# Second layer norm inside the last two attention tiles, with half of their additions on VectorE

## The chip, the cores and the metric

The kernel runs on one core of a Trainium2 chip. The metric is the device time of one execution in microseconds, as the median of several runs.

## The reference, cut to what matters

Two layers work on x of shape (4, 128, 64, 64): 4 images, 128 channels, 4096 tokens each. The first is a transformer block, the second a convolution with a small state-space scan and a group norm, which the change does not touch. Of the first:

```python
x_ln = layernorm(transpose(x), ln1_w, ln1_b)          # over the 128 channels
q, k, v = split(x_ln @ qkv_w.T)                       # 4 heads of 32
attn = softmax(q k / sqrt(32)); out = attn v          # 4096 x 4096 for each head
x = x + out @ proj_w.T + proj_b
x_ln2 = layernorm(transpose(x), ln2_w, ln2_b)         # the second layer norm
x = x + gelu(x_ln2 @ fc1_w.T + fc1_b) @ fc2_w.T + fc2_b
# layernorm(x) = (x - mean) * rsqrt(mean((x - mean)^2) + 1e-5) * w + b
```

## The kernel before, in words

Each engine has its own instruction list, written out by hand, and the lists meet through counting semaphores only. An engine works strictly in its list's order, so an instruction that waits holds all behind it. The outer loop runs over the 4 images.

**Attention.** Channels lie on the partitions. For each of 4 heads the queries are cut into 8 chunks of 512 tokens, which makes 32 tiles (`NJ`), j = 0 to 31. The tile of head h and chunk i adds its head's part of the output to x's chunk i, so the last tile, 31, completes chunk 7, tile 30 chunk 6, and chunks 0 to 5 are complete before tile 30 begins. Keys are handled in 16 units (`UNITS`) of 256. For unit u TensorE makes the scores (L457, two matmuls) and ScalarE the exp of both (L917, 1024 columns) into one of 8 buffers `p32`. The softmax maxima for a tile are computed two tiles ahead by TensorE and VectorE (L447, L1157); tiles 30 and 31 have none to compute (`has_max` false), and VectorE is nearly idle there.

**The sums.** Units form groups of three (g = 0 to 4), and the last unit is a group by itself. GpSimd adds the first two units of a group (L1395) and then the third (L1399), and for the last unit its two halves (L1404). The result `acc` feeds the sum over keys: the weighted values come in 11 rounds (`pv_round`), each of three matmuls with the values (L472) and one with ones and `acc` (L475), side by side on TensorE. Rounds 2g and 2g + 1 belong to group g, and round 2g waits for its second addition through the semaphore `s_acc`. `acc` has three buffers; GpSimd's first addition waits until the rounds of three groups ago are done.

**Steps.** TensorE's list is in steps: step u of tile j holds the scores of unit u + 3 (three ahead, into the next tile at the end; they wait for exp u + 1), then a round (0 to 10 at steps 3, 4, 6, 7, 9, 10, 12, 13, 15 and steps 0, 1 of the next tile), and at step 11 the projection (L490) of the tile before. ScalarE puts five instructions on the previous tile's sums between its exps of units 4 to 8: a copy (L936), a logarithm (L927), three exps (L931). VectorE then scales the sums' output (L1180), and adds the projection to x (L1186).

**Second layer norm.** It begins when tile 31 is finished. For each of 8 chunks: mean by a matmul with 1/128 (L549), x - mean on VectorE (L1229), square on ScalarE (L946), mean of squares by a matmul (L556), logarithm and exp to get the inverse deviation on ScalarE (L952, L956), product on VectorE (L1239), weight and bias on GpSimd (L1413). The mean is three chunks ahead of the rest. Four PSUM banks hold means, four variances. Then ScalarE loads the table for Gelu.

**MLP.** fc1 (L574) of all chunks waits for the last logarithm of the norm, since it uses the same PSUM banks; Gelu is on ScalarE (L964), fc2 on TensorE (L583), the addition to x on VectorE. The second layer's first convolution is interleaved with it.

**Banks.** Maxima, the turned maxima and the projections go round three PSUM banks (4, 5, 7), in an order counted by `s_red`.

Of the kernel before, what the change touches and what calls it, by code (L numbers as in the profile page):

```python
# [39 lines left out]
TC = 512  # L40
# [6 lines left out]
AHEAD = 3  # L47
# [32 lines left out]
RING = ring_order()  # L80
RING_FIRST = 2 * TILES + 2
# [40 lines left out]
def build(nc, x_in, consts_in, raw_in, out, B):  # L122
# [7 lines left out]
    with ExitStack() as ctx:  # L130
# [49 lines left out]
        xc2, sq2, rstd2 = (take([NCH, TC]) for _ in range(3))  # L180
# [38 lines left out]
        s_st, s_p32, s_pair, s_acc, s_pv, s_oev = sems("st p32 pair acc pv oev")  # L219
# [23 lines left out]
        MEAN4, VAR4 = 0, 4  # L243
# [108 lines left out]
        def in_ring(b, j, what, real):  # L352

            p = RING.index(what)
            before = sum(real[:p - 2]) if p >= 3 else p - 2
            return RB3[p % 3], RING_START + b * RING_IMAGE + RING_FIRST + j * len(RING) + before
# [14 lines left out]
        def _(pe):  # L371
# [19 lines left out]
            with pe.Fori(0, B) as b:  # L391
# [70 lines left out]
                def pv_round(j, h, r):  # L462
# [5 lines left out]
                    if r % 2 == 0:  # L468
                        pe.wait_ge(s_acc, J * GROUPS_J + g + 1)
# [7 lines left out]
                    if r % 2 == 1 or tail:  # L477
                        mm.then_inc(s_pv, 1)

# [24 lines left out]
                def step(j, u, flags, late=None):  # L504
# [8 lines left out]
                    if u == 3 and has_next:  # L513
                        turn_max(J + 1, *in_ring(b, j, "turn", real))
# [8 lines left out]
                    if u == 11 and not first:  # L523
                        out_project(J - 1, *in_ring(b, j, "project", real))

                def attend(j, h, flags, behind):

                    for u in range(2, UNITS):
                        step(j, u, flags, (j, h, ROUND_AT[u]) if u in ROUND_AT else None)
                    for u in range(2):  # L530
                        late = (j, h, ROUND_AT[UNITS + u])
                        if behind is None:
                            pv_round(*late)
                        else:
                            step(j + 1, u, behind, late)
# [3 lines left out]
                tail = b * RING_IMAGE + RING_FIRST + NJ * len(RING)  # L539
                out_project(b * NJ + NJ - 1, RB3[0], tail + 1)  # L540


                pe.wait_ge(s_red, RING_START + (b + 1) * RING_IMAGE)
                L2 = L0 + NCH

                def mean2(i):
                    if i >= 4:
                        pe.wait_ge(s_xc, START + L2 + i - 3)
                    nc.tensor.matmul(ps[:, MEAN4 + i % 4, :], w("mean"), x[:, i * TC:i * TC + TC],  # L549
                                     start=True, stop=True).then_inc(s_mean, 1)  # L550

                def var2(i):
                    pe.wait_ge(s_sq, L2 + i + 1)
                    if i >= 4:
                        pe.wait_ge(s_ln, START + L2 + i - 3)
                    nc.tensor.matmul(ps[:, VAR4 + i % 4, :], w("mean"), sq2[:, i, :],  # L556
                                     start=True, stop=True).then_inc(s_var, 1)

                for i in range(AHEAD):
                    mean2(i)  # L560
                for i in range(NCH):
                    if i + AHEAD < NCH:
                        mean2(i + AHEAD)
                    var2(i)

                G0 = b * NCH

                def fc1(i):
# [3 lines left out]
                    pe.wait_ge(s_ln, START + L2 + NCH)  # L572
# [3 lines left out]
                fc1(0)  # L576

                def fc2(i):
# [6 lines left out]
                    mm.then_inc(s_fc2, 1)  # L585

# [176 lines left out]
                fc1(1)  # L763
# [97 lines left out]
        def _(act):  # L861
# [20 lines left out]
            with act.Fori(0, B) as b:  # L882
# [27 lines left out]
                def attend(j, first, has_next, has_max):  # L910
                    J = b * NJ + j
                    for u in range(UNITS):
# [5 lines left out]
                        if u in READ_SUMS and not first:  # L918
                            read_sums(J - 1, READ_SUMS.index(u) + 1)

# [21 lines left out]
                L2 = L0 + NCH  # L942

                def square2(i):
                    act.wait_ge(s_xc, START + L2 + i + 1)
                    nc.scalar.activation(sq2[:, i, :], xc2[:, i, :], ACT.Square).then_inc(s_sq, 1)  # L946

                for i in range(AHEAD):
                    square2(i)
                for i in range(NCH):  # L950
                    act.wait_ge(s_var, L2 + i + 1)
                    nc.scalar.activation(rstd2[:, i, :], ps[:, VAR4 + i % 4, :], ACT.Ln, bias=vec("eps")).then_inc(s_ln, 1)  # L952
                    if i + AHEAD < NCH:
                        square2(i + AHEAD)
                    act.wait_ge(s_ln, START + L2 + i + 1)
                    nc.scalar.activation(rstd2[:, i, :], rstd2[:, i, :], ACT.Exp, scale=-0.5).then_inc(s_rstd, 1)  # L956
# [140 lines left out]
        def _(dve):  # L1097
# [20 lines left out]
            with dve.Fori(0, B) as b:  # L1118
# [83 lines left out]
                def attend(j, first, has_next, has_max):  # L1202
                    J = b * NJ + j
                    real = ring_real(first, has_next, has_max)
                    bank = lambda what: RB3[RING.index(what) % 3]
# [15 lines left out]
                qchunks(dve, attend)  # L1221
                scale_sums(b * NJ + NJ - 1)
                add_heads(NJ - 1, b * NJ + NJ - 1, RB3[0], 3)
# [3 lines left out]
                def centre2(i):  # L1227
                    dve.wait_ge(s_mean, L2 + i + 1)
                    nc.vector.tensor_tensor(xc2[:, i, :], x[:, i * TC:i * TC + TC], ps[:, MEAN4 + i % 4, :],  # L1229
                                            ALU.subtract).then_inc(s_xc, 1)  # L1230

                for i in range(AHEAD):
                    centre2(i)
                for i in range(NCH):
                    if i + AHEAD < NCH:
                        centre2(i + AHEAD)
                    dve.wait_ge(s_rstd, L2 + i + 1)
                    dve.wait_ge(s_sq, L2 + i + 1)
                    nc.vector.tensor_tensor(xc2[:, i, :], xc2[:, i, :], rstd2[:, i, :], ALU.mult).then_inc(s_z, 1)  # L1239
# [119 lines left out]
        def _(pool):  # L1359
# [9 lines left out]
            with pool.Fori(0, B) as b:  # L1369
# [16 lines left out]
                def attend(j, first, has_next, has_max):  # L1386
# [3 lines left out]
                    for g in range(GROUPS_J - 1):  # L1390
# [6 lines left out]
                        pool.wait_ge(s_p32, J * UNITS + u + 3)  # L1397
                        pool.wait_ge(s_pair, J * (GROUPS_J - 1) + g + 1)
                        nc.gpsimd.tensor_tensor(acc[:, g % ACCS, :], acc[:, g % ACCS, :], p32[:, (u + 2) % NB, :],  # L1399
                                                ALU.add).then_inc(s_acc, 1)  # L1400
# [4 lines left out]
                                            p32[:, (UNITS - 1) % NB, TC:2 * TC], ALU.add).then_inc(s_acc, 1)  # L1405
                qchunks(pool, attend)
                weights(NJ - 1, b * NJ + NJ - 1)

                L2 = L0 + NCH
                for i in range(NCH):  # L1410
                    pool.wait_ge(s_z, L2 + i + 1)
                    pool.sem_inc(s_seen, 1)
                    nc.gpsimd.tensor_scalar(xln2[:, i * TC:i * TC + TC], xc2[:, i, :], vec("ln2_w"), vec("ln2_b"),  # L1413
                                            ALU.mult, ALU.add).then_inc(s_xln, 1)
# [173 lines left out]
```

## Time and profile before

| | us |
|---|---|
| median of 3 runs (6073.37 to 6082.53) | 6077.93 |
| the profiled execution | 6071.63 |
| its span in the profile | 6070.1 |
| TensorE busy | 5475.6 (90%) |
| GpSimd busy | 4926.8 (81%) |
| VectorE busy | 4604.7 (76%) |
| ScalarE busy | 3625.5 (60%) |
| mean granted TensorE clock | 0.949 |

Busy time is summed over the whole span, and stages differ. Engines are PE (TensorE matmul), PEld (its weight loads), DVE (VectorE), ACT (ScalarE), POOL (GpSimd). A matmul's end is modelled, so starts are the better measure of its pace. In image 0 tile 30 runs from about 934 us, tile 31 from about 959 us, and the second layer norm from about 995 us.

### The profile page before, as it was taken

What the parts mean: (1) busy time and instruction counts of PE and PEld (TensorE: products, weight loads), DVE (VectorE), ACT (ScalarE), POOL (GpSimd) and SP (SyncE); (2) the same over time, 40 slices, a digit from 0 to 9 for tenths busy, and PEclk for the clock granted to TensorE, in tenths of its full rate; (3) what the DMA queues carried; (4) which work ended last, traced back from release to release, by engine and by line L of the source; (5) the groups of instructions that cost most, each with busy time, mean ns of one, the idle gap of its engine ahead of it and who ended that gap; (6) DMA issues with size and microseconds to landing.
All of it is one profiled execution on the core that took longest, in us unless ns stands there. A gap on an engine that the chain in (4) does not pass through costs nothing.

```text
span 6070.1 us, 107977 instructions
## 1 busy us (share of the span) xinstructions
PE 5475.6 (90%) x30032; PEld 2133.0 (35%) x30032; DVE 4604.7 (76%) x6380; ACT 3625.5 (60%) x4222; POOL 4926.8 (81%) x2397
## 2 busy tenths in 40 slices
PE   7999998887799999888779999988878999998886
PEld 2222223455222222345522222235542222222554
DVE  6888882898688888288768888828876888882897
ACT  4676766454466666644446666664544767675454
POOL 4999995798499999579849999958984999994898
PEclk8999999898899999989889999998988999999898
DMA  3000000000300000000030000000003000000000
GB/s 71 0 0 0 0 0 1 1 0 0 70 0 0 0 0 0 1 1 0 0 70 0 0 0 0 0 1 1 0 4 67 0 0 0 0 0 1 1 0 14
DMA packets 34769, 46.75 MB, mean 8 GB/s; under 512 B 5664, under 2 KB 30368, under 8 KB 34464
## 3 DMA queue, kind: packets, MB, share of 16 engines
q1 hardware_dynamic: 34592, 44.47, 3.3%
q8 instruction: 102, 1.67, 0.1%
q14 instruction: 75, 0.61, 0.0%
HBM read 10.63 MB, written 8.39 MB: 3 GB/s over the span
## 4 chain that ended last, share of the span: by engine, by line
PE 70%; DVE 13%; issue 10%; ACT 4%; POOL 2%; DMA 1%; DVEq 0%; SPq 0%; ACTq 0%; POOLq 0%
PE ps L472 20%; PE ps L447 16%; PE ps L457 14%; PE ps L674 3%; DVE arena L1263 3%; PE ps L711 3%; DVE arena L1287 3%; PE ps L598 3%; DVE arena L1157 3%; PE ps L490 2%; ACT ps L1018 1%; PE ps L628 1%; DVE ps L1278 1%; PE ps L574 1%; PE ps L641 1%
## 5 line engine op out<-in xcount | busy, mean ns | idle before, releaser
L1157 DVE TENSOR_REDUCE arena<-ps 128x1 f32<-128x512 f32 x3840 | 2478.9, 687 | 543.3 <-PE ps L447 541.0
L917 ACT ACTIVATE arena<-ps 128x1024 f32<-128x1024 f32 x2048 | 2081.0, 1024 | 1082.6 <-PE ps L457 1047.8
L1395 POOL TENSOR_TENSOR arena<-arena 128x1024 f32<-128x1024 f32 x640 | 1509.3, 2358 | 315.4 <-ACT arena L917 212.7
L1399 POOL TENSOR_TENSOR arena<-arena 128x1024 f32<-128x1024 f32 x640 | 1550.1, 2422 | 50.1
L472 PE MATMUL ps<-arena 128*32 128x512 f32 x8192 | 1492.2, 606 | 38.5 <-POOL arena L1399 38.5
L475 PE MATMUL ps<-arena,cst 128*32 128x512 f32 x2816 | 1474.5, 606 | 0.0
L447 PE MATMUL ps<-arena 96*128 (+1 forms) x3840 | 1386.5, 385 | 23.6 <-DVEq L1176 21.3
L457 PE MATMUL ps<-arena 98*128 (+1 forms) x4096 | 1231.1, 383 | 8.7 <-ACT arena L917 5.1
L1437 POOL TENSOR_TENSOR arena<-arena 128x1024 f32<-128x1024 f32 x440 | 837.0, 1924 | 199.0 <-DVE ps L1278 191.9
L447 PEld LDWEIGHTS ps<-arena 96*128 (+1 forms) x3840 | 369.7, 96 | 1449.8 <-issue 588.0
L1018 ACT ACTIVATE ps<-ps 128x1024 f32<-128x1024 f32 x448 | 431.2, 1006 | 683.5 <-PE ps L674 683.2
L457 PEld LDWEIGHTS ps<-arena 98*128 (+1 forms) x4096 | 383.7, 98 | 504.5 <-issue 213.8
L1263 DVE TENSOR_TENSOR arena<-arena,ps 128x1024 f32<-128x1024 f32 x448 | 522.6, 1214 | 22.8 <-PE ps L711 11.8
L674 PE MATMUL ps<-negA,arena 32*128 32x512 f32 x1792 | 295.9, 733 | 268.0 <-DVE arena L1287 250.6
L1443 POOL TENSOR_TENSOR arena<-arena 128x1024 f32<-128x1024 f32 x220 | 522.6, 2375 | 15.1
L1278 DVE TENSOR_TENSOR ps<-ps,arena 128x1024 f32<-128x1024 f32 x384 | 453.4, 1226 | 88.8 <-ACT ps L1018 78.3
L1287 DVE TENSOR_TENSOR arena<-ps,arena 128x1024 f32<-128x1024 f32 x384 | 450.5, 1215 | 0.0
L711 PE MATMUL ps<-arena,cst 128*128 128x256 f32 (+2 forms) x1664 | 419.6, 397 | 0.0
L472 PEld LDWEIGHTS ps<-arena 128*32 128x32 f32 x8192 | 213.3, 108 | 586.3 <-issue 526.1
L711 PEld LDWEIGHTS ps<-arena,cst 128*128 128x128 f32 x1664 | 280.1, 198 | 129.8 <-issue 109.6
L598 PE MATMUL ps<-x,cst 128*128 (+1 forms) x576 | 289.9, 652 | 0.0
L931 ACT ACTIVATE arena<-arena 32x512 f32<-32x512 f32 x384 | 238.6, 621 | 6.4
(129 smaller groups left out, 4737.3 us busy)
## 6 DMA issues: line engine op xcount, KB each, us to landing
arena<-arena SPq DMA_DIRECT2D x192, 128.0 KB, 3.6
x<-x_in SPq DMA_DIRECT2D x16, 512.0 KB, 7.5
out<-arena SPq DMA_DIRECT2D x16, 512.0 KB, 6.9
arena<-arena SPq DMA_DIRECT2D x256, 1.0 KB
cst<-consts_in SPq DMA_DIRECT2D x1, 2000.5 KB, 7.9
arena<-raw_in SPq DMA_DIRECT2D x1, 192.0 KB, 8.0
```

The source lines that it names most:

```text
L447: nc.tensor.matmul(ps[:, bank, :], qst[0:96, ds(j * TC + m // NCH * 128, 128)], kst[0:96, ds(head + m % NCH * TC, TC)], start=True, stop=T ...
L457: mm = nc.tensor.matmul(ps[:, ST + 2 * (u % 2) + t, :], kst[0:98, ds(head + (2 * u + t) * 128, 128)], qst[0:98, ds(j * TC, TC)], start=Tru ...
L472: nc.tensor.matmul(ps[32 * t:32 * t + 32, OB, :], v_block(h, k), p32[:, k // 2 % NB, TC * (k % 2):TC * (k % 2) + TC], start=(r == 0), stop ...
L475: mm = nc.tensor.matmul(ps[96:128, OB, :], w("ones"), acc[:, g % ACCS, TC * (r % 2):TC * (r % 2) + TC], start=(r == 0), stop=tail)
L711: mm = nc.tensor.matmul(to.rearrange("p (s q e) -> p s q e", s=k, q=RB), w("ident"), of, start=False, stop=(n == FOLDED - 1 and ts != (2, ...
L917: nc.scalar.activation(p32[:, u % NB, :], src, ACT.Exp, scale=SCALE).then_inc(s_p32, 1)
L1157: nc.vector.tensor_reduce(mx[:, m:m + 1], ps[:, bank, :], AX.X, ALU.max).then_inc(s_red, 1)
L1263: nc.vector.tensor_tensor(rows_n_e(states(t, par, pair)), over_n(us[:, par, :], t, pair), over_e(ps[:, BB, :], t, pair), ALU.mult).then_in ...
L1287: nc.vector.tensor_tensor(to, decay(pair), to, ALU.add).then_inc(s_add, 1)
L1395: nc.gpsimd.tensor_tensor(acc[:, g % ACCS, :], p32[:, u % NB, :], p32[:, (u + 1) % NB, :], ALU.add).then_inc(s_pair, 1)
L1399: nc.gpsimd.tensor_tensor(acc[:, g % ACCS, :], acc[:, g % ACCS, :], p32[:, (u + 2) % NB, :], ALU.add).then_inc(s_acc, 1)
L1437: nc.gpsimd.tensor_tensor(of, of, over_e(csb[:, par, :], t, pair), ALU.mult).then_inc(s_hc, 1)
```

## The change

The second layer norm of chunks 0 to 5 moves into the tiles: chunks 0, 1, 2 into tile 30 and 3, 4, 5 into tile 31, each part behind a given unit or step. Chunk 6 straddles the end of tile 31, and chunk 7 follows it. The square moves from ScalarE to VectorE, the weight and bias from GpSimd to VectorE. One PSUM bank holds the mean (4), one the variance (7), and turned maxima and projections use bank 5 in these tiles. In tiles 30 and 31 VectorE, not GpSimd, makes the second addition of each group; TensorE waits there for a new semaphore `s_acc2`. fc1 of chunks 0 and 1 stands ahead of tile 31's projection and waits for the last exp of the attention instead of the last logarithm of the norm. Tiles 0 to 29 and everything behind fc1 of chunk 1 keep their order.

```diff
+MEAN_AT = {1: 0, 5: 1, 9: 2}
+VAR_AT = {3: 0, 7: 1, 11: 2}
+LN_AT = {6: 0, 10: 1, 14: 2}
+EXP_AT = {7: 0, 11: 1, 15: 2}
+CENTRE_AT = {3: 0, 7: 1, 11: 2}
+SCALE_AT = {7: 0, 11: 1, 15: 2}
+ADD_AT = {3 * g + 2: g for g in range(GROUPS_J - 1)}
+        def norm_chunk(j, at, u):
+            return 3 * (j - (NJ - 2)) + at[u] if isinstance(j, int) and j >= NJ - 2 and u in at else None
...
 TensorE
+                    if r % 2 == 0 and g < GROUPS_J - 1 and isinstance(j, int) and j >= NJ - 2:
+                        pe.wait_ge(s_acc2, (2 * b + j - (NJ - 2)) * (GROUPS_J - 1) + g + 1)
+                    elif r % 2 == 0:
                         pe.wait_ge(s_acc, J * GROUPS_J + g + 1)
+                def mean2(i):
+                    if i < 6:
+                        pe.wait_ge(s_red, ring_of(NJ - 2 + i // 3))
+                    else:
+                        pe.wait_ge(s_red, ring_of(NJ - 1) + 2 if i == 6 else RING_START + (b + 1) * RING_IMAGE)
+                    if i:
+                        pe.wait_ge(s_xc, START + L2 + i)
+                    nc.tensor.matmul(ps[:, MEAN2, :], w("mean"), x[:, i * TC:i * TC + TC], ...
+                def var2(i):
+                    pe.wait_ge(s_sq, L2 + i + 1)
+                    pe.wait_ge(s_ln, START + L2 + i)
+                    nc.tensor.matmul(ps[:, VAR2, :], w("mean"), sq2[:, i % 4, :], ...
 at the end of each step
+                    if norm_chunk(j, MEAN_AT, u) is not None:
+                        mean2(norm_chunk(j, MEAN_AT, u))
+                    if norm_chunk(j, VAR_AT, u) is not None:
+                        var2(norm_chunk(j, VAR_AT, u))
+                    if u == 13 and isinstance(j, int) and j == NJ - 1:
+                        mean2(6)
 after tile 31's steps, between its rounds 9 and 10
+                                var2(6)
 behind the tiles (the old loop of means and variances goes)
+                fc1(0)
+                fc1(1)
+                out_project(b * NJ + NJ - 1, LONE, ...)
+                mean2(7)
+                var2(7)
 ScalarE, behind exp u
+                        if norm_chunk(j, LN_AT, u) is not None:
+                            log_variance2(norm_chunk(j, LN_AT, u))
+                        if norm_chunk(j, EXP_AT, u) is not None:
+                            deviation2(norm_chunk(j, EXP_AT, u))
 behind the tiles
+                log_variance2(6)
+                deviation2(6)
                 for u in range(1, len(READ_SUMS) + 1):
                     read_sums(b * NJ + NJ - 1, u)
+                log_variance2(7)
+                deviation2(7)
 VectorE, in the loop over u
+                        if not has_max and u in ADD_AT:
+                            add_to_group(j, J, ADD_AT[u])
-                        if u == 3 and has_next:
+                        if u == 3 + 2 * (not has_max) and has_next:
                             max_rows(J + 1, bank("turn"))
-                        if u == 11 and not first:
+                        if u == 11 + 2 * (not has_max) and not first:
                             add_heads(j - 1, J - 1, bank("project"), 2)
+                        if norm_chunk(j, CENTRE_AT, u) is not None:
+                            centre2(norm_chunk(j, CENTRE_AT, u))
+                        if norm_chunk(j, SCALE_AT, u) is not None:
+                            scaled2(norm_chunk(j, SCALE_AT, u))
+                def add_to_group(j, J, g):
+                    dve.wait_ge(s_p32, J * UNITS + 3 * g + 3)
+                    dve.wait_ge(s_pair, J * (GROUPS_J - 1) + g + 1)
+                    nc.vector.tensor_tensor(acc[:, g % ACCS, :], acc[:, g % ACCS, :], p32[:, (3 * g + 2) % NB, :],
+                                            ALU.add).then_inc(s_acc2, 1)
                 def centre2(i):
                     dve.wait_ge(s_mean, L2 + i + 1)
...                                                    # x - mean into xc2
+                    nc.vector.tensor_tensor(sq2[:, i % 4, :], xc2[:, i, :], xc2[:, i, :], ALU.mult).then_inc(s_sq, 1)
+                def scaled2(i):
...                                                    # xc2 * rstd2 into xc2
+                    nc.vector.tensor_scalar(xln2[:, i * TC:i * TC + TC], xc2[:, i, :], vec("ln2_w"), vec("ln2_b"),
+                                            ALU.mult, ALU.add).then_inc(s_xln, 1)
                 qchunks(dve, attend)
+                centre2(6)
+                scaled2(6)
                 scale_sums(b * NJ + NJ - 1)
+                add_heads(NJ - 1, b * NJ + NJ - 1, LONE, 3)
+                centre2(7)
+                scaled2(7)
 GpSimd
-                        pool.wait_ge(s_p32, J * UNITS + u + 3)
-                        pool.wait_ge(s_pair, J * (GROUPS_J - 1) + g + 1)
-                        nc.gpsimd.tensor_tensor(acc[:, g % ACCS, :], acc[:, g % ACCS, :], p32[:, (u + 2) % NB, :],
-                                                ALU.add).then_inc(s_acc, 1)
+                        if has_max:
...                                                    # the same four lines
```

## Rows read from the trace of the kernel before

**Rows 1.** Busy time of each engine by stretches of image 0 (us, instructions), granted clock.

```profile
933.90:959.20 25.30, 21.71 (x131) 4.41 (x130) 4.22 (x8) 19.58 (x22) 24.81 (x11) 1.00 0.00 1
959.20:984.30 25.10, 18.14 (x114) 4.00 (x114) 3.28 (x2) 15.96 (x18) 24.71 (x13) 1.00 0.01 1
...
988.30:1001.30 13.00, 8.04 (x9) 3.02 (x10) 3.25 (x5) 4.34 (x7) 0.00 (x0) 0.61 0.00 0
...
1008.60:1017.60 9.00, 4.14 (x9) 1.16 (x7) 4.79 (x7) 7.37 (x13) 3.06 (x5) 1.00 0.01 2
1017.60:1022.40 4.80, 4.75 (x7) 2.01 (x8) 0.86 (x2) 3.40 (x6) 2.72 (x3) 0.64 0.00 0
```

**Rows 2.** Waits in 933.9 to 988.3 us: total us, times, longest.

```profile
PE ps L472 <- POOL arena L1399: 9.6, 9, 2.8
```

**Rows 3.** Timeline of both tiles, image 0: start us, us, engine, line, what.

```profile
934.92 0.61 PE L457 MATMUL ps<-arena 98*128 98x512 f16 x2
...
951.67 1.02 PE L490 MATMUL ps<-arena 96*128 96x512 f32 x2
...
952.83 0.75 DVE L1186 SCALAR_TENSOR_TENSOR x<-ps,cst,x 128x512 f32<-128x512 f32 x1 [6.39 <-PE ps L490]
...
959.20 0.60 PE L457 MATMUL ps<-arena 98*128 98x512 f16 x2
...
959.73 0.63 PE L472 MATMUL ps<-arena 128*32 128x512 f32 x3
...
961.27 0.62 PE L472 MATMUL ps<-arena 128*32 128x512 f32 x2
...
961.45 1.02 ACT L917 ACTIVATE arena<-ps 128x1024 f32<-128x1024 f32 x1 [0.59 <-PE ps L457]
...
983.75 0.79 PE L472 MATMUL ps<-arena 128*32 128x512 f32 x3 [2.82 <-POOL arena L1399]
```

**Rows 4.** Timeline of the second layer norm, image 0: variance, mean, logarithm.

```profile
1001.75 1.02 PE L556 MATMUL ps<-arena,cst 128*128 128x512 f32 x2
...
1002.61 1.02 PE L549 MATMUL ps<-x,cst 128*128 128x512 f32 x2
...
1002.81 0.69 ACT L952 ACTIVATE arena<-ps,cst 128x512 f32<-128x512 f32 x1 [0.60 <-PE ps L556]
```

**Rows 5.** One VectorE line (ns min/median/max), then VectorE among GpSimd's additions, image 0.

```profile
L1354 DVE TENSOR_TENSOR arena<-arena,x x16: 1217/1219/1226, 1521.8 to 6065.0; 128x1024 f32<-128x1024 f32 x16
...
958.11 1.28 POOL L1404 TENSOR_TENSOR arena<-arena 128x512 f32<-128x512 f32 x1
...
969.08 2.38 POOL L1395 TENSOR_TENSOR arena<-arena 128x1024 f32<-128x1024 f32 x1
...
969.47 2.53 DVE L1180 TENSOR_TENSOR arena<-arena 96x512 f32<-96x512 f32 x1 [15.90 <-ACT arena L931]
...
971.53 2.67 POOL L1399 TENSOR_TENSOR arena<-arena 128x1024 f32<-128x1024 f32 x1
```

**Rows 6.** Timeline from the copy of the sums to the first Gelu, image 0.

```profile
988.28 0.60 ACT L936 ACTIVATE arena<-ps 128x512 f32<-128x512 f32 x1 [8.53 <-PE ps L475]
...
991.53 0.69 DVE L1180 TENSOR_TENSOR arena<-arena 96x512 f32<-96x512 f32 x1 [12.39 <-ACT arena L931]
...
992.35 2.07 PE L490 MATMUL ps<-arena 96*128 96x512 f32 x2 [4.11 <-DVE arena L1180]
...
1015.16 0.63 ACT L956 ACTIVATE arena<-arena 128x512 f32<-128x512 f32 x1
...
1018.28 1.28 ACT L957 ACT_TABLE_LOAD   x1
1019.58 0.69 ACT L964 ACTIVATE arena<-ps,cst 128x512 f32<-128x512 f32 x1
```

**Rows 7.** The same copy and first Gelu in image 2.

```profile
4015.72 0.60 ACT L936 ACTIVATE arena<-ps 128x512 f32<-128x512 f32 x1 [6.84 <-PE ps L475]
...
4047.11 0.69 ACT L964 ACTIVATE arena<-ps,cst 128x512 f32<-128x512 f32 x1
```

More of the change, by code:

```diff
@@ L46 @@
 LAG = 3
-AHEAD = 3
 NB = 8
@@ L179, in build @@
         xln2, hid = take([N]), take([4, TC])
-        xc2, sq2, rstd2 = (take([NCH, TC]) for _ in range(3))
+        used[0] = 2 * N
+        xc2, rstd2 = take([NCH, TC]), take([4, TC])
+        used[0] = 4 * N
+        sq2 = take([4, TC])
         used[0] = 0
@@ L217, in build @@
         s_sm, s_red, s_cneg, s_ct, s_chi, s_clo, s_cdma = sems("sm red cneg ct chi clo cdma")
-        s_st, s_p32, s_pair, s_acc, s_pv, s_oev = sems("st p32 pair acc pv oev")
+        s_st, s_p32, s_pair, s_acc, s_acc2, s_pv, s_oev = sems("st p32 pair acc acc2 pv oev")
         s_lns, s_rcp, s_on, s_pcur, s_proj = sems("lns rcp on pcur proj")
@@ L242, in build @@
         FC1, FC2 = 0, 4
-        MEAN4, VAR4 = 0, 4
+        MEAN2, VAR2 = 4, 7
+        LONE = 5
         YB, BB = 4, 5
@@ L350, in qchunks, with ring_bank, in_ring @@
             body(NJ - 1, False, False, False)
-        def in_ring(b, j, what, real):
+        def ring_bank(what, has_max):
+            return RB3[RING.index(what) % 3] if has_max else LONE
+        def norm_chunk(j, at, u):
+            return 3 * (j - (NJ - 2)) + at[u] if isinstance(j, int) and j >= NJ - 2 and u in at else None
+        def in_ring(b, j, what, real, has_max=True):
             p = RING.index(what)
             before = sum(real[:p - 2]) if p >= 3 else p - 2
-            return RB3[p % 3], RING_START + b * RING_IMAGE + RING_FIRST + j * len(RING) + before
+            return ring_bank(what, has_max), RING_START + b * RING_IMAGE + RING_FIRST + j * len(RING) + before
         def heads(eng, body):
@@ L478, in pv_round @@
                         mm.then_inc(s_pv, 1)
+                L2 = L0 + NCH
+                ring_of = lambda j: RING_START + b * RING_IMAGE + RING_FIRST + j * len(RING)
+                def mean2(i):
[5 more added lines that the diff above has]
+                        pe.wait_ge(s_xc, START + L2 + i)
+                    nc.tensor.matmul(ps[:, MEAN2, :], w("mean"), x[:, i * TC:i * TC + TC],
+                                     start=True, stop=True).then_inc(s_mean, 1)
+                def var2(i):
+                    pe.wait_ge(s_sq, L2 + i + 1)
+                    pe.wait_ge(s_ln, START + L2 + i)
+                    nc.tensor.matmul(ps[:, VAR2, :], w("mean"), sq2[:, i % 4, :],
+                                     start=True, stop=True).then_inc(s_var, 1)
                 def turn_max(J, bank, free):
@@ L538, in _ @@
                 heads(pe, attend)
[L539 to L564, printed above, removed]
                 G0 = b * NCH
@@ L1204, in attend @@
                     real = ring_real(first, has_next, has_max)
-                    bank = lambda what: RB3[RING.index(what) % 3]
+                    bank = lambda what: ring_bank(what, has_max)
                     if has_next:
@@ L1404, in attend @@
                     nc.gpsimd.tensor_tensor(acc[:, (GROUPS_J - 1) % ACCS, 0:TC], p32[:, (UNITS - 1) % NB, 0:TC],
-                                            p32[:, (UNITS - 1) % NB, TC:2 * TC], ALU.add).then_inc(s_acc, 1)
+                                            p32[:, (UNITS - 1) % NB, TC:2 * TC],
+                                            ALU.add).then_inc(s_acc, 1 if has_max else GROUPS_J)
                 qchunks(pool, attend)
                 weights(NJ - 1, b * NJ + NJ - 1)
[L1409 to L1414, printed above, removed]
                 M0 = b * NM
```

55 lines of the change are left out of this document (26 added, 29 removed).

## The prediction

> **What bounds the kernel now.** I read first the share of each engine in equal stretches around the place of the change, then the waits, then the order of instructions there. TensorE bounds most of an image, but not here. In the last two attention tiles of image 0, TensorE is busy 21.71 us of 25.30 and 18.14 us of 25.10 while GpSimd is busy 24.81 and 24.71 [rows 1]: GpSimd sets the pace, and the waits say so, the weighted-value rounds waiting for its second addition [rows 2]. from step 0 of tile 30 to step 0 of tile 31 it is 959.20 - 934.92 = 24.3 us, from there to the copy of the sums 988.28 - 959.20 = 29.1 us [rows 3, 6]. Behind that copy comes a stretch that no engine fills: the copy starts at 988.28 and the first Gelu at 1019.58, 31.3 us [rows 6]; in image 2 it is 4047.11 - 4015.72 = 31.4 us [rows 7]. It holds the end of the attention, the whole second layer norm and a table load. The reader is to see one engine too busy for 53 us and then none busy for 31 us; the change touches both.
>
> **What a step costs TensorE.** A pair of scores and a round come every 961.27 - 959.73 = 1.54 us when nothing holds them; an fp32 matmul of 512 columns adds 0.86 us (1002.61 - 1001.75), a projection as much, and its result is in the next engine's hands 1.06 us after its start (1002.81 - 1001.75) [rows 3, 4]. An exp takes ScalarE 1.02 us [rows 3].
>
> **Part 1: seven means and seven variances go into the tiles.** Of these 14 matmuls the last variance stands behind the tiles' last additions, so 13 lie in the two tiles: 13 x 0.86 = 11.2 us. TensorE has 50.40 - 39.85 = 10.55 us idle in the two tiles [rows 1]. If every gap could be filled the tiles would grow by 0.6 us. They were 0.6 us from being bound by TensorE with this load, so taking additions off GpSimd buys no shorter tile; it makes room for the matmuls.
>
> **Part 2: the second addition on VectorE.** GpSimd's addition takes 2.38 us; on VectorE the nearest row, two SBUF inputs of 1024 columns, has a median of 1.219 us [rows 5]. Ten per image move. A group of three units then needs 2.4 + 1.25 = 3.7 us in series, against 3 x 1.6 = 4.8 us between groups: alone it no longer bounds. But the two engines take turns on something. A VectorE multiply of two SBUF operands, 0.69 us when GpSimd is quiet (at 991.53), took 2.53 us at 969.47, when GpSimd's addition ran until 971.46: it ended 0.54 us after that; and the GpSimd addition behind it took 2.67 where the one ahead took 2.38 us [rows 5, 6]. So a VectorE instruction with two SBUF inputs waits for the running GpSimd instruction, and the other way round. The additions, squares and scalings that are new on VectorE are all of this kind. By full durations the turns of a tile sum to 5 x 2.38 + 1.28 (the half addition) + 5 x 1.22 + 0.69 + 3 x (0.69 + 0.69 + 0.7) = 26.2 us [rows 5], near the tile's own 25 to 27: not an idle resource.
>
> The Trainium skill (SBUF — State Buffer, Who interferes with whom) says the shared port pair is an exclusive lock held for a whole instruction; the trace agrees, with the 2.53 us above. Its page Perfetto Trace Analysis, Optimizing Scalar/DVE Operations, warns that moving work between VectorE and GpSimd "might not help" for this reason. By that warning the tiles would be bound by the turns; worked out from the rows that is the 26.2 us, 1 us over what TensorE needs, and such waits are in rivals D and E.
>
> **Walking the queues.** I put the steps one behind another with these durations, t = 0 at step 0 of tile 30, exps 1.02 us, each released by its scores and by its place behind the logarithms and roots in ScalarE's queue. Mean 0 starts at 2.9 and arrives at 3.95; centring ends at 4.65; the square then finds GpSimd's addition of group 1 (3.3 to 5.7) and ends at 6.2, when TensorE had wanted it at 6.0: 0.25 us. Chunk 1's square meets group 2's addition (9.45 to 11.8), ends at 12.35, wanted at 13.1: nothing. The addition of group 2, behind two scaling instructions of chunk 0 in VectorE's queue, ends at 14.75, wanted at 14.9: just nothing. Around group 3 it goes wrong: GpSimd's addition of 14.15 waits for VectorE until 14.75 and ends at 17.0, so the scaling of the sums and VectorE's addition slip to 18.75, GpSimd's group 4 gets the port next (18.75 to 21.0), and the square of chunk 2, ready at 19.45, ends at 21.55, wanted at 19.7: 1.9 us. Behind the waiting variance stand the scores of unit 15 and every later round, and ScalarE's last exp waits for them. The tile ends at 27.5 instead of 24.3. Tile 31 repeats it, loses 0.55 us more at the variance of chunk 6 and 0.5 us because the logarithm and root of chunk 6 stand ahead of the copy of the sums: copy at 30.35 instead of 29.1. **Tiles: +3.2 + 1.25 = +4.5 us an image**; bounds +0.6 (all gaps filled) and +9 (seven squares each wait a whole addition, 7 x 2.38 = 16.7, half of it hidden by the rounds between mean and variance, and the 0.6).
>
> **Part 3: what is left behind the tiles.** From the copy: 3.25 to the scaling of the sums, 0.69 for it, 0.13 + 1.16 for the projection at full clock (951.67 to 952.83), 0.75 to add it, 1.1 mean 7, 1.45 centring and square, 1.1 variance 7, 1.3 logarithm and root, 1.3 table load: 12.2 us [rows 3, 4, 6]. GpSimd is quiet then, so no turns; the last scaling, by VectorE, lies beside the table load. fc1 of chunks 0 and 1 now stands in front of the projection: 4 x 0.86 = 3.4 us against the 4.1 us the projection waits anyway, so nothing. 31.3 - 12.2 = 19.1 us saved. Of the clock the rows show: granted 0.61 (most of it at the lower level, 1.2 of 2.4 GHz) in 988.3 to 1001.3, after TensorE had waited 2.8 us and then stood still, and 1.00 in 1008.6 to 1017.6, where it was busy 4.14 us of 9.0 [rows 1, 3]. The new tail is about as thin as the latter, then idle for 4 us: I take 1 us for a matmul or two at half clock. Bounds: 0, and 6.0 us if all of it runs at half (the projection at 992.35 took 2.07 where 1.02 is full clock, so 3 x 1.05, and 6.9 us instead of 4.1 for fc1). **Tail: -18.1 us.**
>
> The last scaling, on VectorE with per-partition scalars, has no row of this shape: between nothing and the 1.22 us of twice the columns, I take 0.7 from the nearest, the 0.69 us multiply; it is off the path. The Trainium skill (VectorE: DVE Perf Modes, The perf-mode tier table) has fp32 tensor_scalar from SBUF at two elements a cycle; that would make it an estimated 0.4 us and the turns of a tile 25.3 us.
>
> **Part 4: the MLP.** Both Gelus of chunk 0 find their fc1 ready, where the second waited before; the half clock before (0.64 in 1017.6 to 1022.4 [rows 1]) fell on fc1 and now falls on fc2 and fc1 of chunk 2. I take 0, between -1.5 and +2. The squares leave ScalarE for VectorE; ScalarE was busy 19.58 of 25.3 us [rows 1] and gains 3 x 1.3 us: not a bound. Steady tiles are not changed.
>
> **Sum.** +4.5 - 18.1 = -13.6 us an image, -54 us for four. The profiled execution took 6071.63 us (span 6070.1), so 6017; it lies 6.3 us under the median 6077.93, and the prediction for the median is 6078 - 54 = 6024 us.
>
> **Rivals.**
> A, the forecast: 6024.
> B, the port waits hide, since GpSimd has half its work left: tiles +0.6, so -17.5 x 4 = -70: 6008. For it: GpSimd falls to about 14 us busy a tile. Against: the walk shows the port passing to GpSimd just ahead of a square.
> C, half clock in the tail: 5 us an image more, -34: 6044. For it: every image shows a half-clock stretch here before; against: the sparse stretch at 1.00.
> D, slower. Each chunk runs mean, VectorE, variance, logarithm in ScalarE's queue, and the exps behind the logarithm hold the scores. If each of six chunks costs a whole GpSimd addition, an exp and a logarithm, 2.38 + 1.02 + 0.69 = 4.1 us, the tiles grow by 25 us: 0.6 + 24.6 - 18.1 = +7 an image, 6106. It decides from 17.5 / 6 = 2.9 us a chunk. Against: scores run three units ahead and the walk finds 0.7 us a chunk.
> E, the work is only shifted: the tiles grow by about what the tail loses, 6078, if a chunk costs near 2.9 us.
>
> **How the numbers follow.** A 60% (its own range 6008 to 6042), B 14%, C 16%, E 6%, D 4%. Within 0.2% (12 us) is about what cannot be told from no change: faster 0.90, same 0.06, slower 0.04. Range 6000 to 6058: below, B with both Gelus' 1.5 us; above, C with the tiles' upper bound.
>
> **What would show it.** Copy to first Gelu near 13 us instead of 31.3; step 0 to step 0 near 27 instead of 24.3; GpSimd near 14 us busy a tile; additions on VectorE at 1.22 us, some stretched to 2 or 3; TensorE waiting for VectorE's square at the third chunk's variance. Wrong: tiles over 32 us (D or E), a copy-to-Gelu of 18 us at half clock (C), or any change in the tiles with maxima.

## The result and the profile after

The changed kernel takes 6026.26 us (median of 4 runs, 6023.14 to 6031.81); the kernel before, run beside it, takes 6076.45 us (4 runs, 6073.37 to 6082.53). The ratio is 0.9917, its 95% interval 0.9900 to 0.9934: faster by 0.8%. The forecast was 6024 us. Run again in a later comparison the changed kernel took 6031.97 us (6 runs), ratio 0.9933 (0.9916 to 0.9950).

The total came out nearer to the forecast than the change itself did, so it is split first. In each profiled execution I measured four stretches of every image: from the image's first exp to the copy of the last tile's sums (all tiles), from that copy to the first Gelu, from there to the scan's first exp (the MLP), and start and scan (identical code in every version; some 16 us behind the last image are left out). Averages over the four images, in us, to about 0.1; the last column is the sum over four:

```
kernel                       tiles   to Gelu    MLP     sum    start+scan, x4
before                       882.2      31.2   48.0   961.4    2208.5
after                        889.3      14.0   48.3   951.6    2200.1
after, again (c1)            889.4      13.7   48.3   951.4    2218.8
e1 additions alone           873.3      30.5   48.0   951.8    2220.8
e1 again (c2)                873.2      30.5   48.1   951.8    2205.2
e2 norm alone                894.9      13.1   48.1   956.1    2216.8
e3 GpSimd held               886.5      13.4   48.1   948.0    2221.0
e4 square on ScalarE         885.9      13.0   48.3   947.2    2220.4
e5 tail kept busy            889.3      12.6   46.1   948.0    2204.8
e6 half-width statistics     887.7      12.9   48.0   948.6    2220.4
e7 e4 and e5                 885.6      12.6   46.1   944.3    2212.9
e8 e4 and e6                 884.7      13.5   48.0   946.2    2219.4
e9 fc1 later                 889.9      15.2   46.6   951.7    2211.4
```

The change itself is worth 961.4 - 951.6 = 9.8 us an image, 39 us for four, where 13.6 and 54 were forecast. The spans of the two profiled executions differ by 6070.1 - 6022.6 = 47.5 us; 8.4 us of that is start and scan, which the change doesn't touch and which scatter by some 20 us from execution to execution.

The windows of after, as in [rows 1] (busy us and instructions of TensorE, its weight loads, VectorE, ScalarE, GpSimd; then the granted clock): tile 30 and tile 31 to the copy in image 0, tile 31 to the copy in image 1, and the two stretches behind the copy.

```profile
932.61:960.70 28.09, 25.89 (x138) 6.64 (x135) 22.06 (x23) 21.50 (x27) 13.12 (x7) 1.00 0.00 1
960.70:993.07 32.37, 30.05 (x149) 7.66 (x146) 22.37 (x21) 21.10 (x27) 14.03 (x7) 0.95 0.00 1
2465.63:2496.93 31.30, 28.50 (x149) 7.51 (x146) 22.28 (x21) 21.13 (x28) 14.03 (x7) 1.00 0.00 1
993.10:1006.60 13.50, 7.62 (x14) 2.24 (x12) 5.27 (x8) 5.64 (x9) 0.00 (x0) 0.81 0.00 1
1006.60:1012.80 6.20, 4.86 (x7) 2.16 (x8) 0.77 (x2) 2.51 (x6) 0.00 (x0) 0.59 0.00 0
```

Image 0's tile 31 has a granted clock of 0.95 and takes 1.1 us longer than image 1's, which ran at full clock throughout.

GpSimd falls from 24.81 and 24.71 us [rows 1] to 13.12 and 14.03, and TensorE is now busy 25.89 us of 28.09. The wait for GpSimd's second addition, 9.6 us in all [rows 2], has gone. What TensorE waits for instead (total us, times, longest, 932.6 to 993 us):

```profile
PE ps L516 <- DVE arena L1272: 4.5, 4, 1.9
```

The timeline of after between the two step 0s (as [rows 3]; L475 scores, L1444 GpSimd's first addition, L1260 VectorE's second, L1267 centring, L1272 square, L516 variance, L1279 weight and bias):

```profile
932.61 0.60 PE L475 MATMUL ps<-arena 98*128 98x512 f16 x2
...
945.93 0.55 DVE L1279 TENSOR_SCALAR arena<-arena,cst 128x512 f32<-128x512 f32 x1
...
947.52 2.86 DVE L1208 TENSOR_TENSOR arena<-arena 96x512 f32<-96x512 f32 x1
...
951.44 0.67 DVE L1267 TENSOR_TENSOR arena<-x,ps 128x512 f32<-128x512 f32 x1
951.74 2.34 POOL L1444 TENSOR_TENSOR arena<-arena 128x1024 f32<-128x1024 f32 x1 [1.91 <-ACT arena L941]
952.15 2.48 DVE L1272 TENSOR_TENSOR arena<-arena 128x512 f32<-128x512 f32 x1
954.68 1.13 PE L516 MATMUL ps<-arena,cst 128*128 128x512 f32 x2 [1.86 <-DVE arena L1272]
956.39 1.22 DVE L1260 TENSOR_TENSOR arena<-arena 128x1024 f32<-128x1024 f32 x1
960.67 0.61 PE L475 MATMUL ps<-arena 98*128 98x512 f16 x2
```

The square of chunk 2 starts 0.41 us after GpSimd's addition and ends 954.63 - 954.08 = 0.55 us after it; the variance behind it on TensorE waits 1.86 us. The same 1.86 us stands in each of the four images, in both tiles.

Behind the tiles, image 0 (as [rows 6]; L529 projection, L510 mean 7, L955 and L959 logarithm and root, L985 table load, L992 Gelu, L602 fc2):

```profile
993.07 0.58 ACT L976 ACTIVATE arena<-ps 128x512 f32<-128x512 f32 x1
...
996.30 0.69 DVE L1208 TENSOR_TENSOR arena<-arena 96x512 f32<-96x512 f32 x1 [1.83 <-ACT arena L971]
997.11 1.12 PE L529 MATMUL ps<-arena 96*128 96x512 f32 x2 [0.72 <-DVE arena L1208]
999.23 1.12 PE L510 MATMUL ps<-x,cst 128*128 128x512 f32 x2 [0.99 <-DVE x L1214]
1001.85 2.08 PE L516 MATMUL ps<-arena,cst 128*128 128x512 f32 x2 [1.50 <-DVE arena L1272]
1003.96 0.69 ACT L955 ACTIVATE arena<-ps,cst 128x512 f32<-128x512 f32 x1 [7.70 <-PE ps L516]
1005.33 1.28 ACT L985 ACT_TABLE_LOAD   x1
1006.62 2.42 ACT L992 ACTIVATE arena<-ps,cst 128x512 f32<-128x512 f32 x4
1007.94 3.78 PE L602 MATMUL ps<-arena,cst 128*128 128x512 f32 x4 [4.02 <-ACT arena L992]
```

From the copy to the Gelu it is 13.55 us, where [rows 6] have 31.3. In image 2 (as [rows 7]) it is 14.3:

```profile
3995.32 0.58 ACT L976 ACTIVATE arena<-ps 128x512 f32<-128x512 f32 x1
4008.28 1.28 ACT L985 ACT_TABLE_LOAD   x1
4009.58 2.42 ACT L992 ACTIVATE arena<-ps,cst 128x512 f32<-128x512 f32 x4
```

### The profile page after: what moved, and what is told of

Its sections match the earlier page's. It is cut to its first block and busy times, and to the rows that moved or that the text cites. A ratio compares the mean times of both kernels' runs of the same rounds, so it can differ in the third digit from the quotient of the medians.

```text
span 6022.6 us, 107969 instructions
## 1 busy us (share of the span) xinstructions
PE 5475.8 (91%) x30032; PEld 2138.1 (36%) x30032; DVE 4727.8 (79%) x6484; ACT 3602.9 (60%) x4190; POOL 4807.0 (80%) x2325
## 5 line engine op out<-in xcount | busy, mean ns | idle before, releaser
L1444 POOL TENSOR_TENSOR arena<-arena 128x1024 f32<-128x1024 f32 x640 | 1510.9, 2361 | 399.1 <-ACT arena L941 296.1
L475 PE MATMUL ps<-arena 98*128 (+1 forms) x4096 | 1231.0, 383 | 4.6 <-DMA arena<-arena 3.2
L475 PEld LDWEIGHTS ps<-arena 98*128 (+1 forms) x4096 | 386.8, 98 | 493.8 <-issue 221.9
L1312 DVE TENSOR_TENSOR arena<-arena,ps 128x1024 f32<-128x1024 f32 x448 | 522.9, 1216 | 27.9 <-PE ps L666 17.2
```

Source lines behind the costliest of these rows:

```text
L475: mm = nc.tensor.matmul(ps[:, ST + 2 * (u % 2) + t, :], kst[0:98, ds(head + (2 * u + t) * 128, 128)], qst[0:98, ds(j * TC, TC)], start=Tru ...
L1312: nc.vector.tensor_tensor(rows_n_e(states(t, par, pair)), over_n(us[:, par, :], t, pair), over_e(ps[:, BB, :], t, pair), ALU.mult).then_in ...
L1444: nc.gpsimd.tensor_tensor(acc[:, g % ACCS, :], p32[:, u % NB, :], p32[:, (u + 1) % NB, :], ALU.add).then_inc(s_pair, 1)
```

## The experiments

Diffs are against the changed kernel, save where they name the kernel before. A ratio is to the kernel before in runs of the same comparison: 6073.57 us for e1 to e4 (9 runs), 6075.28 for c1, c2, e5 and e6 (11 runs), 6076.51 for e7 to e9 (11 runs).

### What each half of the change is worth

**e1**, only the additions move; the layer norm stays behind the attention.

```diff
 the kernel before
+                        if not has_max and u in ADD_AT:
+                            add_to_group(j, J, ADD_AT[u])     # VectorE, waits and all as in the change
...                                                    # turned maxima and addition to x two units later, as in the change
-                        pool.wait_ge(s_p32, J * UNITS + u + 3)   ...
+                        if has_max:                               # GpSimd's second addition
```

> The kernel before with only the second additions of tiles 30 and 31 moved to VectorE; the norm stays behind the tiles. Theory T (TensorE is next behind GpSimd): a tile costs TensorE 11 x 1.54 + 5 x 0.43 + 0.86 = 20 us, so step 0 to step 0 falls from 24.3 to 20 to 21 us, step 0 of tile 31 to the copy from 29.1 to about 22, the tail keeps 31.3: about -11 us an image, 6032 us. Rival P (turns at the shared port bind): each VectorE addition waits for a GpSimd one, tiles not under 23 us, at most -5 an image, 6056 us or more. Rival N (moving work between the two buys nothing): 6076.

6041.43 us (5 runs), ratio 0.9942 (0.9928 to 0.9955). The tiles shrink by 8.9 us an image and the tail by 0.7. The window from step 0 of tile 30 to step 0 of tile 31:

```profile
935.50:957.10 21.60, 20.48 (x123) 4.24 (x121) 8.24 (x11) 18.26 (x21) 13.47 (x8) 1.00 0.00 1
```

21.6 us in place of 24.3, with TensorE busy 20.48: the tile is now bound by TensorE. The forecast's sentence that fewer additions on GpSimd buy no shorter tile doesn't hold.

**e2**, only the norm moves; GpSimd keeps both additions.

```diff
-                        if not has_max and u in ADD_AT:
-                            add_to_group(j, J, ADD_AT[u])     # VectorE
-                        if has_max:
+                        if True:                                  # GpSimd's second addition
```

> The changed kernel with GpSimd making all additions again; the norm stays in the tiles. Theory T (GpSimd sets the pace and each new two-input VectorE instruction delays it by about 0.45 us): tiles of 25.5 + 10 x 0.45 = 30 us and about 35 us to the copy, the tail 14: 4.5 us an image over the changed kernel, 6044 us. Rival (the norm fits into the gaps, the additions did not matter): as the changed kernel, 6026 us, or below it.

6053.15 us (5 runs), ratio 0.9960 (0.9947 to 0.9974): tiles +12.7 us an image, tail -18.1. Two thirds of what the tail saves is lost in the tiles. A window in tile 31:

```profile
962.00:992.00 30.00, 25.46 (x123) 6.48 (x122) 20.49 (x12) 20.22 (x26) 27.15 (x12) 0.94 0.00 1
```

GpSimd is busy 27.15 us of 30.00 and sets the pace still. Five of its ten additions there take 2.68 to 2.82 us, the other five 2.36 to 2.43 (the median of all second additions is 2.36): some are stretched by the turns with VectorE, not all. With the norm in the tiles, moving the additions is worth 894.9 - 889.3 = 5.6 us there, so the additions help with the norm as without it.

**c1 and c2**, the change and e1 again, side by side, the kernels unaltered, to weigh the two against each other.

> The changed kernel once more, beside the additions alone on the same chip. By stretches of its first profile, tiles and tail together are only 2 us an execution shorter than with the additions alone (889.3 + 14.0 against 873.4 + 30.5 us an image), yet the medians differ by 15 us; the rest lies at the start of images (408.6 against 418.9 us in sum) and in the scans (1791.5 against 1801.9), which both kernels have alike. If that was chance: within 5 us of the additions alone. If it belongs to the kernel: 15 us below it again, 6026 us, with the same stretches short.

> Additions alone, repeated. If the 15 us over the changed kernel were chance: 6030 to 6035 us and within 5 us of it. If they belong to the kernel: 6041 us again.

6031.97 us (0.9933, 0.9916 to 0.9950) and 6032.16 us (0.9934, 0.9915 to 0.9952), 6 runs each: no difference; the 15 us between their first medians did not come back. The stretches say the same, 951.4 and 951.8 us an image. On top of the moved additions the moved norm costs 889.4 - 873.2 = 16.2 us in the tiles and saves 30.5 - 13.7 = 16.8 us behind them. The whole gain of the change is had by its additions alone. The norm's move, which alone is worth 961.4 - 956.1 = 5.3 us an image (e2), adds nothing once the additions have moved.

### Who makes the variance of the third chunk wait

**e3**, GpSimd's addition of the fourth group waits until VectorE's square of that chunk is made.

```diff
                         pool.wait_ge(s_pv, ...)                   # GpSimd's first addition
+                        if not has_max and g == GROUPS_J - 2:
+                            pool.wait_ge(s_sq, L0 + NCH + 3 * (j - (NJ - 2)) + 3)
```

> The changed kernel with one more wait: in tiles 30 and 31 GpSimd's first addition of group 4 waits for the square of the third chunk. Theory T (the square takes 2.48 us because that addition has the port, and TensorE waits 1.86 us for it): the square falls to 0.69 us, the wait of 1.86 us at the third variance goes, -3.7 us an image, 6011 us. Rival Q (the square is late because of what stands ahead of it in VectorE's queue): the wait stays, 6026 us. Rival R (the held addition is late for its round): TensorE waits at round 8 instead, 6020 to 6035 us.

6030.75 us (5 runs), ratio 0.9923 (0.9909 to 0.9936). Tiles -2.8 us an image against after. The timeline (here L1272 is the square, L1446 GpSimd's addition):

```profile
952.36 0.69 DVE L1272 TENSOR_TENSOR arena<-arena 128x512 f32<-128x512 f32 x1
...
953.11 1.13 PE L516 MATMUL ps<-arena,cst 128*128 128x512 f32 x2
953.23 2.65 POOL L1446 TENSOR_TENSOR arena<-arena 128x1024 f32<-128x1024 f32 x1 [3.19 <-DVE arena L1272]
...
953.69 2.48 DVE L1279 TENSOR_SCALAR arena<-arena,cst 128x512 f32<-128x512 f32 x1
...
958.55 0.63 PE L492 MATMUL ps<-arena 128*32 128x512 f32 x3 [0.38 <-DVE arena L1260]
```

The square takes 0.69 us in both tiles of all four images, and the variance waits 0.06 to 0.08 us for it instead of 1.86. Part comes back: the weight-and-bias instruction now meets GpSimd (2.48 us instead of 0.55), and a later round waits 0.38 us for VectorE's addition. The median doesn't show the gain clear of scatter: 6011 us was expected, and the interval of its ratio overlaps the changed kernel's. In the profiled execution start and scan took 2221.0 us, 20.9 us more than in after's.

**e4**, the square of the third chunk of each tile goes to ScalarE, ahead of exp 14.

```diff
 ScalarE
+                        if u == 14 and isinstance(j, int) and j >= NJ - 2:
+                            square2(3 * (j - (NJ - 2)) + 2)
 VectorE, centre2
+                    if i in (2, 5):
+                        return                                    # its square is ScalarE's
```

> The changed kernel with the square of the third chunk of each tile on ScalarE, ahead of exp 14. Theory T: ScalarE takes no turn at the port, the square is done 0.7 us after the centring instead of 2.5 us, the wait of 1.86 us at the third variance all but goes, -3.6 us an image, 6012 us. Rival Q (VectorE's queue): 6026 us. Rival S (ScalarE's exp 14 is 0.7 us late and the scores behind it wait): half of the gain, 6019 us.

6021.41 us (4 runs), ratio 0.9906 (0.9891 to 0.9921). Tiles -3.4 us an image, of 2 x 1.86; in tile 31 the waits for the squares of chunks 3 and 6 grow from 0.46 to 0.72 us and from 0.47 to 1.50. GpSimd keeps its place and VectorE its other work, and the third chunk's wait has gone. With e3, where VectorE's queue stayed as it was, this shows that it was the turn with GpSimd that held the square. As in e3, the medians' intervals overlap the changed kernel's (6012 us was expected), and the gain is read from the stretches.

Not all of it is the wait alone. From tile 29's copy to tile 31's, images at full clock take 28.06 + 28.11 = 56.17 us in after and 26.20 + 27.30 = 53.50 in e4: 2.7 us. The rest is half clock: in after, c1, e5 and e9, which all have the 1.86 us wait, 11 of 16 images have a granted clock of 0.94 in one or both of the two tiles and take 1.1 to 1.6 us longer in such a tile; in e3, e4, e7 and e8 none of 16 has.

### What the half clock costs

**e5**, six spare matmuls into an unused bank keep TensorE busy behind the tiles.

```diff
 TensorE, behind the tiles
+                def fill(n):
+                    for _ in range(n):
+                        nc.tensor.matmul(ps[:, OB, :], w("mean"), x[:, 0:TC], start=True, stop=True)
+                fill(1)                                           # behind the projection
                 mean2(7)
+                fill(1)
                 var2(7)
+                fill(4)
```

> The changed kernel with six spare matmuls, whose results nobody reads, in TensorE's gaps of the tail: one behind the projection, one behind mean 7, four behind variance 7. Theory C (the tail's half clock costs what it seems): variance 7 takes 1.1 instead of 2.08 us, the fc2 and fc1 behind it run at full clock, about -1 us from copy to Gelu and -1.5 us behind it, -10 us in all. Rival G (ScalarE's Gelus set the pace there): -1 us an image, -4 us. Rival W (the spare matmuls stand in the way): slower than the changed kernel.

6014.42 us (6 runs), ratio 0.9902 (0.9884 to 0.9919). Copy to Gelu 12.6 us for 14.0, the MLP 46.1 for 48.3: -3.6 us an image. The window of the tail, and its last variance (here L1279 is the square):

```profile
995.00:1008.00 13.00, 11.51 (x26) 4.31 (x24) 5.29 (x8) 6.08 (x10) 0.00 (x0) 1.00 0.00 1
```

```profile
1003.75 1.13 PE L516 MATMUL ps<-arena,cst 128*128 128x512 f32 x2 [0.65 <-DVE arena L1279]
```

The granted clock is 1.00 where after has 0.81 and 0.59, and the variance takes 1.13 us instead of 2.08. The last image of c1 shows it without spare matmuls: its variance 7 happens to take 1.12 us, and copy to Gelu is 12.6 us. Rival C's mechanism is at work in the changed kernel at 3.6 us an image. But C spoke of the stretch from copy to Gelu, and there it is 1.4 us, where the forecast took 1 and C 5 us more; the other 2.2 us lie behind the Gelu.

### Does TensorE's own work bound the tiles

**e6**, means and variances of six chunks read and make 256 of 512 columns, and their readers repeat the half; half of the statistics are left out.

```diff
+                    wide = TC // 2 if i < 6 else TC
-                    nc.tensor.matmul(ps[:, VAR2, :], w("mean"), sq2[:, i % 4, :],
+                    nc.tensor.matmul(ps[:, VAR2, 0:wide], w("mean"), sq2[:, i % 4, 0:wide],
 and so the mean; centre2 and log_variance2 read the half twice
```

> The changed kernel with the mean and the variance of chunks 0 to 5 taken over the first 256 of 512 columns only and used for both halves (it leaves out half of these statistics), so that twelve matmuls cost TensorE 0.43 instead of 0.86 us; all instructions and waits of the other engines stay. Theory T (with the norm in them the tiles are bound by TensorE): first exp to copy falls by 12 x 0.43 = 5.2 us, less where the square is waited for, so 4 to 5 us an image, -18 us. Rival P (the turns at the port bind the tiles): under 1.5 us an image, within 6 us of the changed kernel.

6031.15 us (6 runs), ratio 0.9928 (0.9909 to 0.9946). Tiles -1.6 us an image (885.9, 888.3, 890.8, 885.7 by image, two of them with a stretch at half clock), of 12 x 0.43 = 5.2 us of matmul taken out. The two undisturbed images lie 2.9 us under the 888.7 of after's. Part of the rest came back as waits for squares, 6.6 us an image in place of 5.0; chunk 2 in image 2 (L1280 the square, L518 the variance):

```profile
3960.98 2.12 DVE L1280 TENSOR_TENSOR arena<-arena 128x512 f32<-128x512 f32 x1
...
3963.16 0.70 PE L518 MATMUL ps<-arena,cst 128*128 128x256 f32 x2 [2.15 <-DVE arena L1280]
```

**e8**, the edits of e4 and e6 together.

> The half-width statistics of chunks 0 to 5 (half of these statistics left out) together with the third chunk's square on ScalarE. With VectorE's square there, 5.2 us less work on TensorE had shortened first exp to copy by 1.6 us on average. Theory B (both bound the tiles in turn: TensorE's work and, at the third variance, the turn at the port; with the port's wait gone TensorE's saving comes through): 885.8 - 4 to 5 = 881 to 882 us from first exp to copy. Rival P (port turns of the other squares and of the additions take the saving): 884 us or more.

6019.02 us, ratio 0.9903 (0.9887 to 0.9919). Tiles 884.7 us, only 1.2 less than e4. The third chunk's variance waits 0.65 us here, by the profile for ScalarE (L959), which now makes the square, and all waits of the statistics sum to 4.7 us an image, where e4 has 2.6. Halving the statistics buys little even with most of the known wait gone; TensorE's work isn't the only bound. Other port turns and queues stand close behind; which of them binds then is open.

### Order in the tail, and the best version

**e9**, fc1 of chunks 0 and 1 goes behind the last variance.

```diff
-                fc1(0)
-                fc1(1)
                 out_project(b * NJ + NJ - 1, LONE, ...)
                 mean2(7)
                 var2(7)
+                fc1(0)
+                fc1(1)
```

> The changed kernel with fc1 of chunks 0 and 1 behind variance 7 again instead of ahead of the last projection. The prediction put their place ahead of it at no cost. Theory: there it costs nothing, and behind the variance it costs 3 us an image, since TensorE then has only 2.7 us until the first Gelu and is at half clock; the projection starts no earlier than now: 6043 us. Rival (the place does not matter, TensorE is idle in both): as the changed kernel, 6031 us.

6030.33 us, ratio 0.9921 (0.9907 to 0.9935). Copy to Gelu 15.2, MLP 46.6: 61.8 together, where after has 62.3 and its repeat 62.0. In sum the place of fc1 doesn't matter; what I expected of it fell. It only moves the half clock: from copy to Gelu the granted clock is 0.59 to 0.67 by image (after 0.72 to 0.81), in the MLP 0.99 to 1.00 (after 0.93 to 0.95).

**e7**, the edits of e4 and e5 together.

> Both gains together: the third chunk's square on ScalarE (first exp to copy 885.8 instead of 889.4 us) and the six spare matmuls in the tail (copy to the scan's first exp 58.7 instead of 62.2 us). Theory: they lie in different stretches, so they add: 7 us an image under the changed kernel, about 6004 us, 885.8 + 12.6 + 46.1 us in these stretches. Rival: the tail begins at another state of the clock and one of the two is lost, 6014 us.

6009.14 us (4 runs), ratio 0.9886 (0.9869 to 0.9902), the lowest median of all; the interval overlaps those of e5 and e8, and the stretches set it apart. The gains add: tiles 885.6, tail 12.6, MLP 46.1, which is 7.3 us an image less than after.

A kernel with the additions alone and spare matmuls in its tail was not run. That tail has a granted clock of 0.79 to 0.84 too, so how much of the 951.8 - 944.3 = 7.5 us between e1 and e7 needs the norm inside the tiles is open.

## Why the prediction was right, step by step

- **GpSimd sets the pace of the two tiles: right.** With nothing but its additions moved (e1), the tiles lose 8.9 us.
- **Additions and squares at 1.22 and 0.69 us, stretched by turns: right.** The port's turn does what the walk said, at the place and size it said: variances of chunks 2 and 5 held 1.86 us (walk: 1.85), those of chunks 0 and 3 0.34 and 0.46 us (0.25), chunks 1 and 4 not at all; e3 and e4 take the 1.86 us away. The last scaling took 0.55 us (0.7 taken), off the path.
- **Tiles +4.5 us: mis-sized, +7.1 measured.** Tile 30 took 28.06 us (27.5 expected, 24.3 before), tile 31 to the copy 32.4 (30.35, 29.1 before). But both figures of tile 31 are of image 0 and hold half clock (0.95 and 0.94). At full clock, step 0 of tile 31 to the copy is 31.30 us in after (image 1) and 27.38 before (image 2):

```profile
959.20:988.28 29.08, 22.07 (x132) 4.86 (x128) 3.28 (x2) 15.96 (x18) 25.57 (x14) 0.94 0.00 1
3988.34:4015.72 27.38, 20.37 (x132) 4.52 (x128) 3.28 (x2) 15.94 (x19) 25.57 (x14) 1.00 0.00 1
```

  Both rows are the kernel before, images 0 and 2. Like for like the two tiles grew by 3.8 + 3.9 = 7.7 us, 3.2 more than the forecast's 4.5. The largest part is the base: the walk ran at full clock and its 30.35 was set against the 29.1 of image 0, 1.7 us too long. The second is TensorE's own work in tile 31: 31.30 = 28.50 busy + 0.46 + 1.86 + 0.47 of waits for squares. These waits are the walk's, 2.8 us for 0.25 + 1.85 + 0.55. Of the 28.50, 0.38 is fc1, running while the copy is late (the walk's 0.5), so the rest is 28.1, where the walk had 30.35 - 0.25 - 1.85 - 0.55 - 0.5 = 27.2. Over the 20.37 before, eight matmuls (means and variances 3 to 6) cost 0.97 us each, not 0.86; one between two rounds starts 1.06 us ahead of the next (2494.51 to 2495.57). In tile 30 they cost the 0.86, and there the forecast is short by 0.6 us.
- **The lower bound of +0.6 us: too low.** All 14 matmuls lie ahead of the copy and not 13, and at their measured cost, with fc1's 0.4 us and the 10.6 us that TensorE is idle before, the tiles would grow by 2.7 us with every gap filled. With 5.0 us of waits that is the 7.7. The range's upper end is also off by its own terms: C with the tiles' upper bound makes -4.1 x 4, so 6062 and not 6058.
- **Tail -18.1 us: right, -17.2 measured.** In image 0 the steps are 3.23 us to the scaling, 0.81 to the projection, 1.23 to its addition, 0.89 to the mean, 1.15, 1.47 to the variance, 2.11 for it at half clock, 1.37, 1.29: 13.55 us against 12.2 + 1. The 1 us taken for the clock is the variance's 2.08 instead of 1.13; images 1 and 2 take 14.3 us each in all.
- **MLP 0: right (+0.3), but two things cancel in it.** The granted clock of this stretch is 0.98 before and 0.93 to 0.95 in after; fc1 of two chunks went out of it, and more half clock came in. At 1.00 (e5) it takes 2.2 us less.
- **"Taking additions off GpSimd buys no shorter tile; it makes room for the matmuls": half of a truth.** Alone the additions bring 9.6 us an image, as much as everything together, and with the norm in place they bring 956.1 - 951.6 = 4.5 us (e2 against after). The sum was right to count both, but it credits the gain to the norm's tail, when that is paid for by 16 us of longer tiles. The Trainium skill (Perfetto Trace Analysis, Optimizing Scalar/DVE Operations) warns that such a move "might not help"; for the additions it did help. In e1 the turns of a tile sum, by the forecast's way of counting without the norm, to 5 x 2.38 + 1.28 + 5 x 1.22 + 0.69 = 20.0 us, no more than TensorE's 20.5, and the tile takes 21.6; what bears the warning out is the 1.86 us, once the norm's squares take turns too.
- **Rivals.** B (port waits hidden) is refuted by the 1.86 us. C has the right mechanism but not its size: the tail took 14.0 us and not 18, and 1.4 us of that is half clock by e5. D and E needed 2.9 us a chunk; the waits are (0.34 + 1.86 + 0.46 + 1.86 + 0.47) / 7 = 0.7 us a chunk, though E's idea of a shift is true of the norm's move once the additions have moved.
- **The total.** -39 us was done by the change; 6078 - 39 = 6039. That 6026 was measured first and 6032 later is scatter; in the first profiled pair 8.4 us of it lie in start and scan. The repeat has 6032, 43 us under its neighbour. By the split, 6024 was met with 8 to 15 us of luck (6032 and 6039).

## What to carry to other kernels

Price each half of a combined change by itself: here a forecast of the pair came out near, and one half brought all of it. Where an engine is full after the change, add up its busy time from the window that ends where the next stage starts, and then add the waits, with base and walk at the same granted clock. When VectorE and GpSimd share a stage, look for the instruction of VectorE on which TensorE waits and move that one (to ScalarE: -3.4 us an image in the tiles), and keep TensorE fed through a thin tail (six spare matmuls: -3.6 us).

## What the hardware showed unexpectedly

- VectorE's fp32 instruction with one SBUF tile and two per-partition scalars (L1279) takes turns with GpSimd as well: 0.55 us alone, 2.48 us when GpSimd's addition has started before it (e3), and GpSimd's small copy (L1433) took 0.28 us where VectorE was quiet, 0.75 in after behind VectorE's work, and 1.30 in e3 beside its addition.
- Identical code takes unequal time in one execution, with the granted clock and TensorE's busy time as the differences that the rows show: the scan of two images, kernel before, 446.70 us at 0.91 and 452.80 at 0.89.

```profile
1067.60:1514.30 446.70, 366.14 (x2240) 231.99 (x2240) 386.96 (x355) 208.54 (x265) 382.50 (x188) 0.91 0.00 0
2580.10:3032.90 452.80, 373.32 (x2240) 235.63 (x2240) 387.52 (x355) 208.47 (x265) 382.48 (x188) 0.89 0.00 0
```

  What sets it there was not tried. So two profiled executions of this kernel are best compared stretch by stretch.
